# Attention and a block-quantised feed-forward layer: four small pieces of work moved between engines and places in the step

**Trace summary.** How to read it: one execution, slowest core, us unless ns; L and a number is a source line. 1 busy time by engine, 2 the same in 40 slices (tenths; PEclk the granted TensorE clock), 3 DMA queues, 4 the chain that set the end, 5 groups by cost and what they waited for, 6 DMA issues and landing times.

```text
span 558.0 us, 10646 instructions
## 1 busy us (share of the span) xinstructions
PE 464.8 (83%) x3360; PEld 239.4 (43%) x3360; DVE 494.8 (89%) x985; ACT 363.8 (65%) x665; POOL 336.1 (60%) x391
## 2 busy tenths in 40 slices
PE   0425566766787999999999999999999999898995
PEld 0223333323343455555455545554554545344442
DVE  5998999999885799999999999999999999767875
ACT  7646536576767676877778686866766576674442
POOL 6887666566552346556656575555466555748873
PEclk9999999988887999999999999999999999999999
DMA  6498679683576093529155705933290500000000
GB/s 235 147 192 242 152 136 128 190 132 78 57 112 96 1 95 89 99 33 159 39 77 60 128 9 71 91 89 58 33 94 4 76 4 20 21 2 20 19 21 38
DMA packets 62262, 46.69 MB, mean 84 GB/s; under 512 B 4096, under 2 KB 52992, under 8 KB 62208
## 3 DMA queue, kind: packets, MB, share of 16 engines
q1 hardware_dynamic: 54800, 32.52, 38.2%
q10 hardware_dynamic: 7408, 13.50, 8.9%
HBM read 33.55 MB, written 12.06 MB: 82 GB/s over the span
## 4 chain that ended last, share of the span: by engine, by line
PE 28%; DVE 26%; issue 20%; POOL 14%; ACT 3%; DMA 2%; POOLq 0%; DVEq 0%; ACTq 0%
DVE nm L797 8%; POOL ffn L507 5%; PE wabs L1159 5%; PE scores L1098 4%; PE scores L1079 4%; PE wabs L1231 4%; PE up_ps L1216 3%; POOL ffn L478 3%; DVE ffn L850 3%; PE gate_ps L1181 3%; DVE wmax L773 2%; DMA xr<-in_L_ffn_w_up 2%; DVE ffn L842 2%; POOL ffn L486 2%; DVE u_max L773 1%
## 5 line engine op out<-in xcount | busy, mean ns | idle before, releaser
L797 DVE TENSOR_REDUCE nm<-scores 128x2 f32<-128x512 f32 x256 | 173.7, 683 | 15.7 <-PE scores L1079 15.0
L602 ACT ACTIVATE pt<-scores 128x512 f32<-128x512 f32 x256 | 151.7, 598 | 43.9 <-PE scores L1098 42.1
L1079 PE MATMUL scores<-kT,qT 96*128 96x256 bf16 x512 | 107.1, 296 | 22.7 <-ACT pt L602 16.8
L478 POOL TENSOR_TENSOR ffn<-ffn,u_inv 128x512 fp8e4<-128x512 f32 x63 | 66.1, 1049 | 79.6 <-DVE u_inv L783 79.4
L1098 PE MATMUL scores<-qT,kT 99*128 99x512 bf16 x256 | 102.1, 403 | 2.7 <-DVE nm L797 2.7
L1079 PEld LDWEIGHTS scores<-kT,qT 96*128 96x128 bf16 x512 | 49.5, 104 | 78.0 <-ACT pt L602 30.8
L507 POOL TENSOR_TENSOR ffn<-ffn,u_exp 128x512 bf16<-128x512 fp8e4 x63 | 66.0, 1048 | 27.2 <-DVE ffn L864 27.2
L1231 PE MATMUL wabs<-wT,ffn 128*128 128x512 bf16 x256 | 65.9, 379 | 2.1 <-ACT ffn L672 2.1
L1216 PE MATMUL up_ps<-wT,ffn 128*128 128x512 bf16 x256 | 65.7, 379 | 1.3 <-DVE ffn L952 1.3
L1181 PE MATMUL gate_ps<-wT,ffn 128*128 128x512 bf16 x256 | 65.7, 378 | 0.0
L1159 PE MATMUL wabs<-pt,va 128*32 128x256 f32 x880 | 60.6, 393 | 4.2 <-ACT ffn L672 2.0
(11 more groups left out here) (95 smaller groups left out, 820.0 us busy)
## 6 DMA issues: line engine op xcount, KB each, us to landing
qT<-q_scratch SPq DMA_DIRECT2D x96, 128.0 KB, 5.7
q_scratch<-qTs SPq DMA_DIRECT2D x8, 960.0 KB, 6.3
xr<-in_x SPq DMA_DIRECT2D x8, 512.0 KB, 6.5
out<-xr SPq DMA_DIRECT2D x16, 256.0 KB, 2.2
xr<-in_L_ffn_w_gate ACTq DMA_DIRECT2D x6, 512.0 KB, 4.4
kT<-q_scratch SPq DMA_DIRECT2D x48, 64.0 KB, 6.7
xr<-in_L_ffn_w_up ACTq DMA_DIRECT2D x5, 512.0 KB, 5.1
xr<-in_L_ffn_w_down ACTq DMA_DIRECT2D x5, 512.0 KB, 6.1
```

The source lines that it names most:

```text
L478: gp.tensor_tensor(blocks(u8), blocks(u[v % 2]), spread(u_inv[:, :]), ALU.mult, saturate=False).then_inc(u8_done, 1)
L602: sc.activation(pt[g % 2][:, tc, hp * 512:hp * 512 + 512], s_bank["exp", 4 * g + n][:, :], ACT.Exp, scale=float(D) ** -0.5).then_inc(exp_d ...
L797: ve.tensor_reduce(nm[:, b % 2, c, h:h + 2], scores, AX.X, ALU.max, negate=True).then_inc(max_done, 1)
L1079: last = te.matmul(s_bank["max", 4 * g + n][:, j * S:j * S + S], qT[b % 2][0:KROWS, G * kv + 2 * hp + j, c * P:c * P + P], kT[b % 3][0:KRO ...
```

**Old kernel.**

- median of 3 runs: 559.79 us (559.37 to 562.82)
- the profiled execution: 559.97 us, its span 558.0 us
- TensorE (PE) busy: 464.8 us, 83%
- VectorE (DVE) busy: 494.8 us, 89%
- ScalarE (ACT) busy: 363.8 us, 65%
- GpSimd (POOL) busy: 336.1 us, 60%
- chain that ended last: PE 28%, DVE 26%, issue 20%, POOL 14%, ACT 3%, DMA 2%

**Computes.**

```python
def _quantize_mx(x, ebits, mfrac, emax_elem, max_norm):
    xb = x.reshape(shp[:-1] + (shp[-1] // BLOCK, BLOCK))
    amax = jnp.max(jnp.abs(xb), axis=-1, keepdims=True)
    sexp = jnp.floor(jnp.log2(jnp.where(amax == 0, 1.0, amax))) - emax_elem
    scale = jnp.exp2(sexp)
    return (_quantize_elem(xb / scale, ebits, mfrac, max_norm) * scale).reshape(shp)

def _mx_linear(x, w):
    return jnp.einsum('bsh,oh->bso', _q_act(x), _q_w(w))

x = x + attention(_layernorm(x), ctx_512, ctx_512)      # softmax(q k / 4) v
h = _layernorm(x)
inter = silu(_mx_linear(h, w_gate)) * _mx_linear(h, w_up)
x = x + _mx_linear(inter, w_down)
```

**Patch.**

- Weights' Abs (ScalarE), with the load of a later chunk that stands behind it, moves from the head of the step to behind the second of the step's four exponentials.
- A chunk's inverse is computed on GpSimd, as a constant minus the exponent, with both as 32-bit integers, just before the scaling that reads it; VectorE computed it before, as exponent times -1 plus the constant. A tile for the constant is set once at the start.
- The first maximum of y (tile 0 alone), with its exponent and inverse, moves on VectorE from the end of its step to behind the first row maximum of the next step. The other tiles' stay.
- The addition of the result of the down product to the residual on GpSimd moves to the next step, where it stands before `restore_y`; the store of that tile moves a step later too.

```diff
@@ -154,6 +154,7 @@
         winv = [sb(f"winv{i}", [P, WB], F32) for i in range(2)]
         wexp = [sb(f"wexp{i}", [P, WB], F32) for i in range(3)]
         wmax = sb("wmax", [P, WB], F32)
+        wtop = sb("wtop", [P, WB], F32)
 
         scores_ps = [ps(f"scores{i}", [P, 2 * S]) for i in range(3)]
         gate_ps = ps("gate_ps", [P, IB])
@@ -178,6 +179,7 @@
         va_one = sem("va_one")
         k_ones = sem("k_ones")
         half_set = sem("half_set")
+        top_set = sem("top_set")
         w_max = sem("w_max")
         w_exp = sem("w_exp")
         w_inv = sem("w_inv")
@@ -324,6 +326,10 @@
             b = batch(s, LAG_LN2)
             return None if b == B - 1 else b
 
+        def by_vector(v):
+
+            return v + LAG_DOWN + 1 >= LONE
+
         def chunk(s, lag):
 
             return W_STEPS.index(s - lag) if s - lag in W_STEPS else None
@@ -445,11 +451,12 @@
                     sp.wait_ge(abank_read, a_read["m", i])
                     for t in range(3):
                         sp.dma_start(qT[b % 2][KROWS + t:KROWS + t + 1, h:h + HH, :], mT[t * HH:t * HH + HH, :]).then_inc(m_loaded, 16)
-                v = stage(s, LAG_DOWN + 1)
-                if v is not None and v % NB == NB - 1:
-                    t = v // NB
-                    sp.wait_ge(out_done, t + 1)
-                    sp.dma_start(out[t // NC, (t % NC) * P:(t % NC + 1) * P, :], xr[:, t // NC, t % NC]).then_inc(out_stored, 16)
+                for lag in (LAG_DOWN + 1, LAG_DOWN + 2):
+                    v = stage(s, lag)
+                    if v is not None and v % NB == NB - 1 and by_vector(v) == (lag == LAG_DOWN + 1):
+                        t = v // NB
+                        sp.wait_ge(out_done, t + 1)
+                        sp.dma_start(out[t // NC, (t % NC) * P:(t % NC + 1) * P, :], xr[:, t // NC, t % NC]).then_inc(out_stored, 16)
             sp.wait_ge(out_stored, 16 * B * NC)
 
         @block.gpsimd
@@ -468,6 +475,8 @@
             gp.memset(va[:, :, :, :, D:D + 1], 1.0).then_inc(va_one, 1)
             pool.wait_ge(va_one, 1)
             pool.wait_ge(half_set, 1)
+            gp.memset(wtop[:, :].bitcast(U32), (254 + 2) << 23).then_inc(top_set, 1)
+            pool.wait_ge(top_set, 1)
 
             def scale_u(s):
 
@@ -516,7 +525,7 @@
 
             def add_down(v):
 
-                if v is not None and v % NB == NB - 1 and v < STEPS - 1:
+                if v is not None and v % NB == NB - 1 and not by_vector(v):
                     pool.wait_ge(down_copied, v // NB + 1)
                     xt = xr[:, v // NB // NC, v // NB % NC]
                     gp.tensor_tensor(xt, xt, res[:, :], ALU.add).then_inc(out_done, 1)
@@ -548,6 +557,11 @@
                 n = chunk(s, 0)
                 if n is not None:
                     pool.wait_ge(w_loaded[n % 3], 16 * (n // 3 + 1))
+                    pool.wait_ge(w_exp, n + 1)
+                    if n >= 2:
+                        pool.wait_ge(w_norm, n - 1)
+                    gp.tensor_tensor(winv[n % 2][:, :].bitcast(U32), wtop[:, :].bitcast(U32), wexp[n % 3][:, :].bitcast(U32),
+                                     ALU.subtract).then_inc(w_inv, 1)
                     pool.wait_ge(w_inv, n + 1)
                     if n >= 2:
                         pool.wait_ge(w_sum, n - 1)
@@ -558,8 +572,8 @@
                     gp.tensor_tensor(blocks(wq[n % 3]), blocks(wq[n % 3]), spread(wexp[n % 3][:, :]), ALU.mult).then_inc(w_scaledback, 1)
                 second_scale(s)
                 restore_u(s)
+                add_down(stage(s, LAG_DOWN + 2))
                 restore_y(s)
-                add_down(stage(s, LAG_DOWN + 1))
                 b = first_stats(s)
                 if b is not None:
                     pool.wait_ge(ln_aggr, 2 * (b + 1))
@@ -688,6 +703,18 @@
                     act.wait_ge(y8_done, t)
                     sc.activation(y, xr[:, t // NC, t % NC], ACT.Identity, bias=shift2[:, t % NC:t % NC + 1],
                                   scale=rstd2[:, t % NC:t % NC + 1]).then_inc(l2_done, 1)
+
+            def weights_abs(s):
+
+                n = chunk(s, 1)
+                if n is not None:
+                    act.wait_ge(w_norm, n + 1)
+                    if n >= 1:
+                        act.wait_ge(w_rounded, n)
+                    sc.activation(wabs[:, :], wy[n % 2], ACT.Abs, scale=MAG).then_inc(w_abs, 1)
+                    if n + 3 < NCHUNK:
+                        act.wait_ge(w_max, n + 1)
+                        load_weights(n + 3)
 
             for n in range(3):
                 load_weights(n)
@@ -698,21 +725,13 @@
                               ACT.Copy, scale=0.0, bias=1.0).then_inc(k_ones, 1)
             for s in range(FIRST, LONE):
                 uses = extra_uses(s)
-                n = chunk(s, 1)
-                if n is not None:
-                    act.wait_ge(w_norm, n + 1)
-                    if n >= 1:
-                        act.wait_ge(w_rounded, n)
-                    sc.activation(wabs[:, :], wy[n % 2], ACT.Abs, scale=MAG).then_inc(w_abs, 1)
-                    if n + 3 < NCHUNK:
-                        act.wait_ge(w_max, n + 1)
-                        load_weights(n + 3)
                 exps(s, 0)
                 copy_down(s)
                 tanh_gate(s)
                 extra(uses[0])
                 q_term(uses[0], 0)
                 exps(s, 1)
+                weights_abs(s)
                 copy_u(s)
                 copy_h(s)
                 q_term(uses[0], 1)
@@ -825,14 +844,6 @@
                         dve.wait_ge(w_scaledback, n - 2)
                     exponent(wexp[n % 3][:, :], wmax[:, :]).then_inc(w_exp, 1)
 
-            def weights_inverse(s):
-                n = chunk(s, 0)
-                if n is not None:
-                    dve.wait_ge(w_exp, n + 1)
-                    if n >= 2:
-                        dve.wait_ge(w_norm, n - 1)
-                    inverse(winv[n % 2][:, :], wexp[n % 3][:, :], -2).then_inc(w_inv, 1)
-
             def weights_add(s):
                 n = chunk(s, 1)
                 if n is not None:
@@ -959,13 +970,32 @@
                     dve.wait_ge(yq_done, t1)
                     ve.tensor_scalar(y8c, y8, 7.5 / 64, -7.5 / 64, ALU.min, ALU.max, saturate=False).then_inc(y8c_done, 1)
 
+            def max_y(t):
+
+                if t is not None:
+                    dve.wait_ge(l2_done, t + 1)
+                    block_max(y_max[:, :], y).then_inc(y_maxed, 1)
+                    dve.wait_ge(y_maxed, t + 1)
+                    dve.wait_ge(yq_done, t)
+                    exponent(y_exp[:, :], y_max[:, :]).then_inc(y_exped, 1)
+
+            def inverse_y(t):
+
+                if t is not None:
+                    dve.wait_ge(y_exped, t + 1)
+                    inverse(y_inv[:, :], y_exp[:, :], 4).then_inc(y_inved, 1)
+
             for s in range(FIRST, LONE):
                 uses = extra_uses(s)
                 t = norm(s, "max")
                 row_max(s, 0)
+                if norm(s - 1, "max") == 0:
+                    max_y(0)
+                    inverse_y(0)
+                if t == 0:
+                    t = None
                 weights_max(s)
                 weights_exponent(s)
-                weights_inverse(s)
                 weights_clip(s)
                 max_u(s)
                 normalise_heads(uses[0])
@@ -997,21 +1027,15 @@
                         if b >= 1:
                             dve.wait_ge(ln_aggr, 2 * b)
                         ve.bn_stats(stats[:, c], xr[:, b, c]).then_inc(ln_stats, 1)
-                if t is not None:
-                    dve.wait_ge(l2_done, t + 1)
-                    block_max(y_max[:, :], y).then_inc(y_maxed, 1)
-                    dve.wait_ge(y_maxed, t + 1)
-                    dve.wait_ge(yq_done, t)
-                    exponent(y_exp[:, :], y_max[:, :]).then_inc(y_exped, 1)
+                max_y(t)
                 if b is not None:
                     for c in range(NC):
                         dve.wait_ge(ln_stats, 2 * b + c + 1)
                         dve.wait_ge(ln_veps, b)
                         dve.wait_ge(ln_done, 2 * b)
                         ve.bn_aggr(meanvar[:, c], stats[:, c]).then_inc(ln_aggr, 1)
-                if t is not None:
-                    dve.wait_ge(y_exped, t + 1)
-                    inverse(y_inv[:, :], y_exp[:, :], 4).then_inc(y_inved, 1)
+                inverse_y(t)
+
             def add_residual(s):
 
                 v = stage(s, LAG_DOWN + 1)
@@ -1224,8 +1248,7 @@
                     blk = v % NB
                     pe.wait_ge(fbank_read, f_read["u", v])
                     if blk == 0:
-                        by_vector = v - 1 + LAG_DOWN + 1 >= LONE
-                        pe.wait_ge(out_done if by_vector else down_copied, v // NB)
+                        pe.wait_ge(out_done if by_vector(v - 1) else down_copied, v // NB)
                     for j in range(IB // P):
```

**Forecast.** It took VectorE to bound the chunk steps, with loads deciding as much in the first 50 us, and TensorE to be nearly always busy in the steady part. Savings of 5.8 us took 559.8 to 554.0 us, range 550.5 to 558.5.

**Effect.** The kernel now needs 1.6% less time.

The changed kernel took 551.48 us (550.77 to 552.47) where the kernel before took 559.66 us (the median of four executions; three gave the 559.79 us above): a ratio of 0.9842, 95% interval 0.9804 to 0.9881, so 1.6% faster (8.2 us by the medians, 8.8 by the ratio). The profiled execution's span went from 558.0 to 550.6 us.

A forecast was written before the change was run, and what follows sets the result against it.

The forecast's parts named there:

- its four terms: Savings in the chunk steps, at the first maximum of y and in the steady part: 2.7 + 2.5 + 0.4 + 0.2 us.
- The Abs's term: Chunk steps, 93 to 155 us: exponentials no longer stand behind the Abs; half of VectorE's 5 us idle goes, 2.5 us.
- The inverse was counted in full: Some 15 later chunk steps: VectorE no longer spends 182 ns on each chunk's inverse, 2.7 us saved.
- The first maximum of y was given 0.4 us: At the first maximum of y: VectorE's 1.1 us stop goes, but TensorE and ScalarE also wait there, 0.4 us saved.
- The residual's addition was given 0.2 us: Steady part: the addition leaves GpSimd's fullest step, but TensorE is busy for 49.26 of 50 us, 0.2 us saved.
- The rival: Load-bound start: some eight loads land half a microsecond later, the later sum waits for the Abs; about 563 us; slower: 0.06.

**Why the prediction was right.**

The prediction was 554.0 us, 550.5 to 558.5, with 0.49 for faster by over 1%; the kernel took 551.5 us. The direction and the main mechanism held; the gain was 8.2 us by the medians (8.8 by the ratio to the executions beside it) and not 5.8, so the time lies near the lower edge of the range. That the sum came within 2.5 us is in part luck: one of its four terms has the wrong sign, and at least one of the others was too small.

**The main cause is the Abs at the head of ScalarE's step.** It waited there for VectorE's rounding of the chunk before, and the step's exponentials stood behind it though their scores were ready; so TensorE waited for free banks and VectorE, in the end, for scores. With the Abs behind the second exponential, TensorE's wait for exponentials before the score products fell from 16.1 to 3.5 us. Moved alone, it took the kernel to 0.9933 of its time, 3.7 us (interval 2.5 to 5.1); with it alone put back in the changed kernel, the ratio was 0.9941 and not 0.9842, so that 5.6 of the 8.8 us went. In all five profiles of kernels with the Abs at the head, the step between the last two chunk maxima took 7.1 to 8.0 us, in all five with it moved 6.3 to 6.6. The load that moved with the Abs was not tried apart from it, but from 48 us on VectorE waited for no chunk's load, before or after. The Trainium skill, in "Perfetto Trace Analysis", section "Tensor Engine Instruction", says that ScalarE, VectorE and GpSimd work off their instructions strictly in order. By that rule, this trace agrees: two exponentials of 0.6 us started only after a wait of 1.37 us and an Abs of 1.03 us that they had nothing to do with.

**The Abs's term was too small.** The prediction took VectorE's idle time from 93 to 155 us, about 5 us, let half of it go and gave the Abs 2.5 us. Alone it gave 3.7 us; the 5.6 us at the other end don't clearly differ from that. The nine steps with both kinds of work depend on each other in a ring: VectorE rounds, ScalarE runs Abs and exponentials, TensorE fills the banks, VectorE takes the maxima. With the Abs moved alone, three of the steps between the 17th and the 24th chunk's maximum became 0.4, 1.3 and 1.4 us shorter, 3.1 us together and not 2.5, and came down to 6.5 us, as long as the steps before them, in which VectorE has next to no idle time; one of the others was 0.7 us longer, at low clock. The stretch behind, from the last chunk to the first block of the feed-forward layer, went from 44.6 to 43.3 us, but it was shorter in every kernel with any of the first three parts, so this isn't shown to be the Abs.

**The inverse was counted in full, and pays only in the steps that the Abs doesn't hold up.** The prediction counted 15 chunks at 182 ns, 2.7 us. With the inverse on GpSimd alone the kernel took 0.9978 of its time, 1.2 us, and the interval reaches past 1 (from 2.7 us won to 0.3 us lost); on top of the moved Abs the ratio goes from 0.9933 to 0.9897, 2.0 us, and these intervals overlap. So the totals leave its size open. The steps show how it works. Steps that no Abs held up became 0.2 us shorter each (6.54 to 6.32, 7.80 to 7.57). The first two steps with exponentials, which the Abs at the head held up, stayed at 6.95 and 7.85 us with the inverse moved alone; with the Abs moved as well they went from 6.55 and 6.54 to 6.33 and 6.38 us.

**The first maximum of y was given 0.4 us, and was probably worth more.** The prediction took the 1.1 us for which VectorE stood there and discounted them. Moved alone the kernel took 0.9980 of its time, undecided. Between a kernel with the Abs and the inverse moved (0.9897) and one with the maximum of y moved as well (0.9862) lie 2 us, but from two separate measurements with overlapping intervals. In the profiles the way from the last chunk's maximum to the first maximum of u is 43.3 to 44.6 us in the five without the move and 40.9 to 43.0 in the five with it; pairs that otherwise have the same parts differ by 1.6 us or more, with a granted clock of 0.88 or 0.89 against 0.92 to 0.96. At the same clock, 0.92, it is 43.3 us with the Abs moved alone and 43.0 with the maximum of y moved alone. Its size stays open, between 0.3 and 3 us.

**The residual's addition was given 0.2 us of gain; it gains nothing and costs 1 us in the tail.** The prediction gave little because TensorE is busy for 49 of 50 us in the steady part; that part takes 315 us with and without the move, so no gain shows. What was missed is the last of these additions: it left the last step with scores for the first step without, where GpSimd is on the path, and VectorE's clip waits 2.00 us for GpSimd instead of 1.05. In the total this is smaller than the scatter: with the addition moved alone the kernel took 1.0010 of its time, with all but the addition 0.9862, with all 0.9840.

**The rival, that the Abs and its load would come late and make the kernel slower, is real and small.** VectorE's sum waits 2.1 us for the Abs in the changed kernel, where it waited 0.2; the chunk loads were not late (VectorE's wait for them fell from 7.8 to 6.5 us), and with the Abs moved alone the 17th chunk's maximum started at 92.6 us instead of 93.0.

What stays open: the four parts alone multiply to 0.990 (0.9933 x 0.9978 x 0.9980 x 1.0010) and together give 0.984. Each of the four is uncertain by about 0.0025, which makes about 0.005 for the product (an estimate), so the 0.006 between them are hardly beyond the scatter. The inverse, which pays in more steps once the Abs is moved, accounts for some of it. The rest may be the maximum of y, or where stretches of low clock fall: between kernels with the same order of instructions they went with differences of up to 2.7 us in two steps.

**What to carry to other kernels.**

On an engine that works in order, a piece with slack that waits for a slow producer must not stand ahead of pieces that are ready and feed others: look for a group with much idle time before it (here 36 us before 24 instructions of 1 us) and ask who stands behind it. Take such waits away first; in the steps that they hold up, work taken off the bounding engine pays nothing until then (two such steps stayed at 6.95 and 7.85 us with the inverse gone from VectorE). Compare step by step kernels that differ in one part: where executions scatter by 6 us in total, a step that VectorE sets repeated to 0.1 us from profile to profile. When a piece moves by one step, look at the last step of the loop too: what is free in the steady part can land on the path of the tail.

**What the runs showed of the hardware.**

Low clock on TensorE costs nothing where another engine sets the pace, and much where TensorE is in the ring. The changed kernel's granted clock was 0.50, so all of it at 1.2 GHz, from 75 to 100 us, where the kernel before had 1.00; VectorE was busy for 24.86 of these 25 us, and two steps there, by the starts of the chunk maxima, took 6.4 and 6.3 us (79.0, 85.4, 91.7) against 6.5 and 6.5 us before (80.0, 86.5, 93.0), which is the inverse that VectorE no longer does. Two kernels with the same order of instructions up to there, one with the inverse moved alone and one with all but the Abs, had 0.50 and 1.00 from 75 to 91 us, with VectorE busy for 15.93 of these 16 us in both, and their chunk maxima start at 78.8, 85.1 and 91.5 us and at 78.8, 85.2 and 91.5. In the changed kernel TensorE had been busy for 14.52 of the 25 us before that stretch and was for 17.48 of the 25 in it. The Trainium skill, in "TensorE: Matmul & The Clock Gate", section "Terms", puts the penalty at the throttled time times one minus the ratio, here half of it. By that rule these 25 us would have cost 12.5 us, an estimate from that page, and this trace doesn't agree: they cost nothing, for VectorE set the pace.

The kernel with the Abs and the inverse moved has the same order of instructions as the changed kernel up to the first maximum of y. Their chunk maxima start within 0.4 us of each other up to 118 us; the next two steps, from the 21st to the 22nd and from there to the 23rd chunk's maximum (steps 21 and 22 here), took 8.6 and 8.4 us in the one and 7.2 and 7.6 us in the other. The stretch from 119 to 135 us, first of the kernel with these two parts:

```profile
119.00:135.00 16.00, 12.15 (x84) 6.21 (x82) 12.93 (x22) 10.46 (x19) 9.10 (x8) 0.79 0.38 82
```

and of the changed kernel:

```profile
119.00:135.00 16.00, 11.19 (x104) 5.31 (x103) 15.15 (x26) 12.46 (x21) 10.62 (x13) 1.00 0.43 83
```

The mean clock of such a stretch doesn't decide, though: the kernel with all but the addition, again with the same order, had 0.84 here and was as fast as the changed kernel over the two steps (14.9 and 14.8 us, against 17.1). What counts is which work the low clock meets. In each of these steps TensorE does sixteen matmuls, the product with the values. In the kernel with the Abs and the inverse moved, in step 21, these matmuls and the wait of VectorE's last maximum of the step:

```profile
122.47 1.93 PE L1163 MATMUL abank<-pt,va 128*32 128x256 f32 x16 [0.34 <-ACT qTs L622]
...
126.17 0.69 DVE L810 TENSOR_REDUCE nm<-scores 128x2 f32<-128x512 f32 x1 [2.18 <-PE scores L1083]
```

and in the same step of the kernel with all but the addition, where that maximum doesn't wait:

```profile
122.25 1.07 PE L1177 MATMUL abank<-pt,va 128*32 128x256 f32 x16 [0.34 <-ACT qTs L622]
```

With these matmuls at 1.93 us, step 21 took 8.6 us; in the three profiles with 1.07 us it took 6.5, 6.8 and 7.2. Step 22 took 8.4 us in the two profiles in which they took 1.9 us and 7.6 us in the two with 1.07 us. In step 20 they took 1.9 us in three of the four profiles and 1.07 in the other, and the step 6.3 or 6.4 us in all. So with one order of instructions these matmuls at low clock went with 0.8 to 2.1 us in one step and with nothing in another. That the clock is the cause is likely; it rests on four profiles. It is a size to reckon with when parts of 1 us are compared: executions of one kernel lay up to 6.5 us apart (554.71 to 561.21 us with the inverse moved alone).

A small operation costs more on GpSimd: the inverse, there a subtraction of two 128x32 tiles, took 298 ns, against 182 ns on VectorE as a product and sum with constants. It was still the right trade: GpSimd's scaling had waited 29.9 us in total for VectorE's inverse before, and VectorE was busy for 24.69 of 25 us from 50 to 75 us. VectorE now waits 2.0 instead of 1.1 us for GpSimd's scaling back.
